# Last attention of a four-block model: the work after its last step moved into its last 28 steps, and the last chunk cut in two sequences

**Profile.** The page is one execution under the profiler, slowest core; times in us unless marked ns, Lnnn a source line. Parts: engine busy times, 40 slices in busy tenths (PEclk is TensorE's granted clock), DMA queues, the critical chain, the costliest instruction groups (busy, mean ns, idle before and its releaser), DMA issues. The chain is left out here.

```text
span 825.0 us, 12506 instructions
## 1 busy us (share of the span) xinstructions
PE 614.5 (74%) x3780; PEld 400.6 (49%) x3781; DVE 498.3 (60%) x1247; ACT 284.3 (34%) x556; POOL 311.5 (38%) x343
## 2 busy tenths in 40 slices
PE   3662699992756789911599999977989899655993
PEld 1362477661545657710365656643234433453762
DVE  5767343333997544349867767679878860554432
ACT  2412133334632133320222212225177886411331
POOL 1000477772000057665889860216201010003772
PEclk9865699997796789965699999989599999956997
DMA  5980111125701021130000000009923400010124
GB/s 184 357 259 0 29 51 51 52 51 181 269 0 52 1 39 52 48 109 0 1 0 1 1 1 1 0 1 199 261 42 59 62 3 2 1 51 23 52 51 125
DMA packets 58401, 56.17 MB, mean 68 GB/s; under 512 B 8880, under 2 KB 48336, under 8 KB 57968
## 3 DMA queue, kind: packets, MB, share of 16 engines
q1 hardware_dynamic: 52880, 44.41, 19.2%
q0 software_dynamic: 5472, 11.15, 5.1%
HBM read 39.03 MB, written 16.32 MB: 67 GB/s over the span
## 5 line engine op out<-in xcount | busy, mean ns | idle before, releaser
L477 POOL DMA_INDIRECT xs<-x_rows_dram,row_in x85 | 81.8, 963 | 278.5 <-DVE row_in L1492 246.9
L486 POOL DMA_INDIRECT y_rows<-ys,row_out x85 | 84.1, 989 | 40.4 <-issue 20.7
L896 PE MATMUL psum<-ident,xn 128*128 128x128 f32 x128 | 29.8, 382 | 81.3 <-DVE xn L1363 81.2
L1867 DVE TENSOR_REDUCE tops<-psum 128x4 f32<-128x1024 f32 x64 | 75.6, 1219 | 20.3 <-PE psum L1226 20.3
L845 ACT ACTIVATE w<-psum 128x512 f32<-128x512 f32 x128 | 73.4, 597 | 29.7 <-PE psum L1247 27.3
L1572 DVE TENSOR_TENSOR hid<-psum,b_all 128x512 f32<-128x512 f32 x62 | 42.9, 692 | 60.0 <-PE psum L995 53.8
L702 ACT ACTIVATE xst<-psum 128x128 f32<-128x128 f32 x85 | 23.6, 278 | 144.5 <-PE psum L985 144.5
L995 PE MATMUL psum<-w_a,xst 128*128 x124 | 68.0, 635 | 4.7 <-issue 3.4
L1011 PE MATMUL psum<-w_a,hidt 128*128 x496 | 65.8, 276 | 0.0
L896 PEld LDWEIGHTS psum<-ident,xn 128*128 128x128 f32 x128 | 21.9, 202 | 88.5 <-DVE xn L1363 67.2
L813 ACT ACTIVATE hid<-psum 128x512 f32<-128x512 f32 x48 | 28.7, 597 | 104.4 <-PE psum L1133 102.4
(11 more groups left out here) (293 smaller groups left out, 1219.2 us busy)
## 6 DMA issues: line engine op xcount, KB each, us to landing
w_a<-in_L_ffn_W SPq DMA_DIRECT2D x2, 2048.0 KB, 9.7
b_all<-in_L_ffn_b SPq DMA_DIRECT2D x2, 2048.0 KB, 19.5
x_rows_dram<-xn SPq DMA_DIRECT2D x12, 256.0 KB, 2.4
buf_a<-y_rows SPq DMA_DIRECT2D x12, 256.0 KB, 4.0
w_b<-q_dram SPq DMA_DIRECT2D x16, 192.0 KB, 4.1
w_b<-k_dram SPq DMA_DIRECT2D x16, 192.0 KB, 5.4
w_b<-in_L_ffn_W SPq DMA_DIRECT2D x1, 2048.0 KB, 15.2
q_dram<-buf_a SPq DMA_DIRECT2D x4, 384.0 KB, 6.5
```

The lines of the kernel that those rows point to most:

```text
L477: gp.indirect_dma_start(out=xs[:, j % 4, :], out_offset=None, in_=x_rows_dram[:, :], in_offset=bass.IndirectOffsetOnAxis(ap=row_in[:, j:j ...
L486: gp.indirect_dma_start(out=y_rows[:, :], out_offset=bass.IndirectOffsetOnAxis(ap=row_out[:, j:j + 1], axis=0), in_=ys[:, j % 4, :], in_of ...
L896: last = pe.transpose(bank(xt_bank(n, c), j * P, (j + 1) * P), xn[:, TPC * c + j, :], ident[:])
L1867: v.tensor_reduce(tops[:, s % 2, :].rearrange("p (z t) -> p z t", z=2)[:, :, 2 * h:2 * h + 2], psum[:, b:b + 2, :].rearrange("p z (t k) -> ...
```

**Old kernel.**

- median of 3 executions: 826.45 us (825.61 to 831.11)
- the profiled execution's own time: 826.71 us
- its span in the trace: 825.0 us
- TensorE products busy: 614.5 us (74%)
- TensorE weight loads busy: 400.6 us (49%)
- VectorE busy: 498.3 us (60%)
- ScalarE busy: 284.3 us (34%)
- GpSimd busy: 311.5 us (38%)
- steps 100 to 127: about 680.7 to 706.8 us in the span
- last step's end to the first read of the logits: 707.13 to 734.32 us

**Computes.**

```python
attn = jnp.einsum('bhqd,bhkd->bhqk', q, k) * scale      # 16 heads of depth 8
attn = jax.nn.softmax(attn, axis=-1)
out = jnp.einsum('bhqk,bhkd->bhqd', attn, v)
out = out.transpose(0, 2, 1, 3).reshape(B, L, C)
return out @ proj_w.T + proj_b
...
x = x + _L3_attn_ref(_layernorm(x, axis=-1), ...)
x = x + _L3_ffn_ref(_layernorm(x, axis=-1), ...)         # starts with x @ Wr + br and an argmax over 8 experts
```

**Change tried.** The unread products of steps 100 to 128 go. The 16 tiles are cut into five units, of 4, 4, 4, 2 and 2 tiles. For the first four, transposition, projection and sum stand inside steps 101 to 123; for the first three, norm, second transposition and logits stand there too. The copies out of PSUM and the sums of these units are on VectorE in one fixed order, between its divisions; the copies were on ScalarE. The bias is added to x earlier, between VectorE's maxima. The reciprocal root of the variance is a power on GpSimd, unit by unit, in place of a root on ScalarE and a reciprocal on VectorE. The last unit, the last sequence, runs after the last step. The diff, cut to its core:

```diff
+        POW = (4, 5, 7)
...
+        UNITS7 = ((0, 4), (4, 8), (8, 12), (12, 14), (14, 16))
+
+        def tiles_of(n, c):
+
+            if c is None:
+                return 0, NTILE
+            return UNITS7[c] if n == 7 else (TPC * c, TPC * (c + 1))
...
         def pool_rstd(gp, n, c):
-            i = slice(TPC * c, TPC * (c + 1))
+            lo, hi = tiles_of(n, c)
             gp.wait_ge(S("var"), norm_no(n, c=c))
-            gp.tensor_tensor(lnt[:, 5, i], lnt[:, 6, i], minus_half[:], ALU.pow).then_inc(S("sd"), 1)
+            gp.tensor_tensor(lnt[:, 5, lo:hi], lnt[:, 6, lo:hi], minus_half[:, 0:hi - lo], ALU.pow).then_inc(S("sd"), 1)
 
...
+            for u in range(len(UNITS7)):
+                pool_rstd(gp, 7, u)
...
-            act_norm(act, n)
+            if n != 7:
+                act_norm(act, n)
...
-            for c in range(NCH):
-                act_xt(act, n, c)
+            if n != 7:
+                for c in range(NCH):
+                    act_xt(act, n, c)
...
-        def act_proj6(act):
-            for c in range(NCH):
-                act.wait_ge(S("ot_ps6"), c + 1)
-                act.activation(buf_a[:, chunk_cols(c)], bank(c % 2), ACT.Copy).then_inc(S("ot6"), 1)
...
-            pe_route(pe, n, wr[cfg["r"]])
+            if n != 7:
+                pe_route(pe, n, wr[cfg["r"]])
...
+            def turn_out(u):
+
+                lo, hi = UNITS7[u]
+                pe.wait_ge(S("o6"), hi)
+                if u >= 1:
+                    pe.wait_ge(S("ot6"), u)
+                for j in range(hi - lo):
+                    last = pe.transpose(bank(0, j * P, (j + 1) * P), xn[:, lo + j, :], ident[:])
+                last.then_inc(S("ot_ps6"), 1)
+
+            def project(u):
+                lo, hi = UNITS7[u]
+                pe.wait_ge(S("ot6"), u + 1)
+                if u >= 1:
+                    pe.wait_ge(S("x_done"), 6 * NCH + u)
+                for j in range(hi - lo):
+                    last = pe.matmul(bank(2, j * P, (j + 1) * P), buf_a[:, tile_cols(lo + j)], w_p6, start=True, stop=True)
+                last.then_inc(S("proj_ps6"), 1)
+
+            def logits(u):
+                lo, hi = UNITS7[u]
+                pe.wait_ge(S("xt"), xt_no(7, u))
+                for i in range(lo, hi):
+                    last = pe.matmul(bank(3, 2 * P + i * E, 2 * P + (i + 1) * E), xt[:, tile_cols(i)], wr[3][:],
+                                     start=True, stop=True)
+                if u + 1 == len(UNITS7):
+                    last.then_inc(S("logit_ps"), 1)
+
+            def beside(n):
+
+                if n == 100:
+                    pe.wait_ge(S("max6"), NB * PAIRS)
+                if n in (101, 104, 109, 121):
+                    turn_out((101, 104, 109, 121).index(n))
+                if n in (103, 106, 111, 123):
+                    project((103, 106, 111, 123).index(n))
+                if n in (112, 116, 120):
+                    pe_xt(pe, 7, (112, 116, 120).index(n))
+                if n in (114, 118, 122):
+                    logits((114, 118, 122).index(n))
...
-                if n == 2 * (NB * PAIRS - AHEAD) + 4:
-                    pe.wait_ge(S("max6"), NB * PAIRS)
-                if n >= 2 * (NB * PAIRS - AHEAD) + 4:
-                    keep_busy(pe, n % 4, 1)
+                beside(n)
             for kt in range(2):
                 weigh(4 * NB - 1, kt)
+            pe_xt(pe, 7, 3)
             back(2 * NB - 1)
-            pe.wait_ge(S("max6"), NB * PAIRS)
-
-            for c in range(NCH):
-                pe.wait_ge(S("o6"), 4 * c + 4)
-                if c >= 2:
-                    pe.wait_ge(S("ot6"), c - 1)
-                for j in range(TPC):
-                    last = pe.transpose(bank(c % 2, j * P, (j + 1) * P), xn[:, TPC * c + j, :], ident[:])
-                last.then_inc(S("ot_ps6"), 1)
-                pe.wait_ge(S("ot6"), c + 1)
-                if c >= 2:
-                    pe.wait_ge(S("x_done"), 6 * NCH + c - 1)
-                for j in range(TPC):
-                    last = pe.matmul(bank(2 + c % 2, j * P, (j + 1) * P), buf_a[:, tile_cols(TPC * c + j)], w_p6,
-                                     start=True, stop=True)
-                last.then_inc(S("proj_ps6"), 1)
+            turn_out(4)
+            project(4)
+            logits(3)
+            pe_xt(pe, 7, 4)
+            logits(4)
...
             v.wait_ge(S("sd"), norm_no(n, tag, c or 0))
-            if n not in (4, 5):
+            if n not in POW:
                 ch.link(v.reciprocal(lnt[:, 5, first:end], lnt[:, 7, first:end]))
...
+            def proj_bias(c):
+                rows = x_sb[:, TPC * c:TPC * (c + 1), :]
+                ch(v.tensor_tensor(rows, rows, pb6.rearrange("p (o d) -> p o d", o=1).to_broadcast([P, TPC, D]), ALU.add))
+
+            def take_out(u):
+                lo, hi = UNITS7[u]
+                v.wait_ge(S("ot_ps6"), u + 1)
+                v.tensor_copy(buf_a[:, lo * P:hi * P], bank(0, 0, (hi - lo) * P)).then_inc(S("ot6"), 1)
+
+            def add(u):
+                lo, hi = UNITS7[u]
+                rows = x_sb[:, lo:hi, :].rearrange("p i d -> p (i d)")
+                ch.wait()
+                v.wait_ge(S("proj_ps6"), u + 1)
+                v.tensor_tensor(rows, rows, bank(2, 0, (hi - lo) * P), ALU.add).then_inc(S("x_done"), 1)
+                v.wait_ge(S("x_done"), 6 * NCH + u + 1)
+                dve_stats(v, ch, 7, u, stats, x_rows)
+
+            def var(u):
+                dve_var(v, ch, 7, stats, c=u)
+
+            def norm(u):
+                dve_norm(v, ch, 7, x_rows, "xn", c=u)
+
+            def take_xt(u):
+                lo, hi = UNITS7[u]
+                v.wait_ge(S("xt_ps"), xt_no(7, u))
+                v.tensor_copy(xt[:, lo * P:hi * P], bank(1, 0, (hi - lo) * P)).then_inc(S("xt"), 1)
+
+            ch.wait()
             for j in range(NB * PAIRS):
                 tallest(j)
                 if j >= AHEAD + 8 and (j - AHEAD - 8) % 4 == 0:
                     divide((j - AHEAD - 8) // 4)
-            for half in range((NB * PAIRS - AHEAD - 9) // 4 + 1, 2 * NB):
-                divide(half)
-            for c in range(NCH):
-                v.wait_ge(S("proj_ps6"), c + 1)
-                ch.link(v.tensor_tensor(x_chunk(c), x_chunk(c), bank(2 + c % 2), ALU.add))
-                rows = x_sb[:, TPC * c:TPC * (c + 1), :]
-                v.tensor_tensor(rows, rows, pb6.rearrange("p (o d) -> p o d", o=1).to_broadcast([P, TPC, D]), ALU.add)\
-                    .then_inc(S("x_done"), 1)
-                v.wait_ge(S("x_done"), 6 * NCH + c + 1)
-                dve_next(v, ch, 7, c)
+                if j in (22, 30, 38, 46):
+                    proj_bias((22, 30, 38, 46).index(j))
+            divide(10)
+            take_out(0)
+            divide(11)
+            add(0)
+            take_out(1)
+            var(0)
+            add(1)
+            norm(0)
+            var(1)
+            take_out(2)
+            divide(12)
+            add(2)
+            norm(1)
+            take_xt(0)
+            var(2)
+            take_xt(1)
+            norm(2)
+            divide(13)
+            take_xt(2)
+            take_out(3)
+            add(3)
+            var(3)
+            divide(14)
+            norm(3)
+            divide(15)
+            take_out(4)
+            take_xt(3)
+            add(4)
+            var(4)
+            norm(4)
+            take_xt(4)
```

More of the change, by code:

```diff
@@ L312, in xn_no @@
         def xn_no(n, c):
-            return 4 * NTILE + TPC * (NORMS.index((n, c)) + 1) if n in (4, 5) else NTILE * n + TPC * (c + 1)
+            return 4 * NTILE + TPC * (NORMS.index((n, c)) + 1) if n in (4, 5) else NTILE * n + tiles_of(n, c)[1]
         def xt_no(n, c):
@@ L461, in _ @@
             for c in range(NCH):
-                sp.wait_ge(S("x_done"), 7 * NCH + c + 1)
+                sp.wait_ge(S("x_done"), 6 * NCH + len(UNITS7) + c + 1)
                 sp.dma_start(out_flat[:, TPC * c:TPC * (c + 1), :], x_sb[:, TPC * c:TPC * (c + 1), :])\
@@ L624, in xt_bank @@
         def xt_bank(n, c):
-            return 2 if n == 5 else 6 if n == 4 and c >= 2 else c % 2
+            return 2 if n == 5 else 6 if n == 4 and c >= 2 else 1 if n == 7 else c % 2
         def act_norm(act, n, tag="x", c=None):
@@ L880, in _ @@
             act_block6(act)
-            act_proj6(act)
             act_moe(act, 7)
@@ L892, in pe_xt @@
             pe.wait_ge(S("xn"), xn_no(n, c))
-            if c >= 2 and n not in (4, 5):
+            if n == 7 and c >= 1:
+                pe.wait_ge(S("xt"), NCH * n + c)
+            elif c >= 2 and n not in (4, 5):
                 pe.wait_ge(S("xt"), NCH * n + c - 1)
-            for j in range(TPC):
-                last = pe.transpose(bank(xt_bank(n, c), j * P, (j + 1) * P), xn[:, TPC * c + j, :], ident[:])
+            lo, hi = tiles_of(n, c)
+            for j in range(hi - lo):
```

(16 more changed lines are left out.)

**Outcome.** The edit saved 1.0% of the run time.

The change takes 821.59 us (median of 7 executions, 817.34 to 822.41) against 831.11 us of the kernel before on the same chip (median of 7, 825.61 to 831.65). The ratio is 0.9898, with a 95% interval of 0.9873 to 0.9923: faster by 1.0%, or 9.5 us between the two medians, where about 16 us were forecast. The profiled execution took 822.41 us; its span in the trace is 820.6 us, against 825.0 us before.

The account below looks back on a forecast made before the run. It took TensorE to bound the last 28 attention steps, with a poorly filled 27.2 us stage after them. 17.2 us less there and 1 back made about 16: 826.45 becomes 810 us, range 804 to 816.

Parts of the forecast that it names:

- The stage behind: After the last step: two tiles remain, a chain of about 20 links at 0.5 us, 10 us instead of 27.2.
- its sum for the steps: In the last 28 attention steps: up to 3.6 us saved on TensorE, that and 1 us more given back.
- The swap of products: In the steps: some 52 added products, about 7.5 us, replace 11.1 us of unread ones; up to 3.6 us less.
- The waits: In the steps: 3.6 us and 1 us more given back for TensorE waiting on VectorE and for moved bias sums.
- the rival that was named: In the steps: TensorE's waits drop its clock to 0.50, 25 us of work nearly doubles, about 834 us; slower had 0.02.
- The level: Whole kernel: the starting time of 826.45 us, from which about 16 us were taken to reach 810.

**Why the prediction was right in its direction and wrong in its size.**

**The main cause of the outcome.** Two stretches matter: the steps, from step 101 to the start of the last 16 weighted sums, and the stage behind them, from there to the first read of the logits. The stage behind shrank as forecast, and that is the whole gain: from 27.19 us to 11.52 us in one profiled execution of the change and 10.64 us in another. The step of the forecast that failed is its sum for the steps. They were to grow by 1 us; they grew by 3.3 us (26.68 to 29.94) where TensorE's clock held, and by 10.7 us (to 37.38) where it fell to 0.50 half way through. So the change is worth 13.3 us in an execution that keeps its clock and 5.0 us in one that doesn't. Only two executions have a trace. Of eleven, five had the mean clock of the one seen falling (0.849 to 0.851) and six that of the one seen holding (0.858 to 0.861), and by this sign, which is not a proof, five lost the clock in the steps. In the first seven it was four, which makes an estimate of 13.3 - 4/7 x 8.3 = 8.6 us, where 8.3 us is the cost of a fall; the two means measured there lie 8.9 us apart (829.2 and 820.4 us).

**The stage behind: right.** An estimate of 20 links at 0.5 us, 10 us in all, met 10.64 us with the clock at 1.00 in the steps and 11.52 us after a fall. The chain of waits of the first has 22 links of 0.07 to 1.11 us, so the count and the mean were right and not only the total.

**The swap of products: the term that was mis-sized.** The forecast set 52 new products at 4.6 us for 32, or 7.5 us, against 11.1 us of unread ones, and so counted TensorE 3.6 us shorter in the steps. But the row that gave 4.6 us for 32 was of 16 products: a float32 product stands in the trace as two instructions. In the steps of the execution that kept its clock, these are the groups put in, with the weight loads (PEld) of one of them:

```profile
L1306 PE MATMUL psum<-att,buf_a 128*128 128x128 f32 x28 | 4.1, 286 | 0.0
...
L1313 PE MATMUL psum<-wr,xt 128*128 128x8 f32 x24 | 3.2, 259 | 0.7 <-DVE xt L1951 0.7
...
L1313 PEld LDWEIGHTS psum<-wr,xt 128*128 128x128 f32 x24 | 2.9, 191 | 2.0 <-DVE xt L1951 1.2 <-issue 0.8
...
L1297 PE MATMUL psum<-ident,xn 128*128 128x128 f32 x14 | 2.4, 285 | 0.0
...
L907 PE MATMUL psum<-ident,xn 128*128 128x128 f32 x12 | 2.0, 286 | 0.0
```

The 52 products are 78 instructions and take 11.7 us; the group of unread products in the same stretch of the kernel before was 10.7 us. By these groups, which overlap with their neighbours, the swap cost 1.0 us. By TensorE's whole busy time in the steps it cost 1.5 us (26.68 us before, 17.33 + 10.86 = 28.19 us after), instead of saving 3.6. The logits were the dearest for what they do: 12 tiles of 8 columns took 3.2 us, with weight loads busy for 2.9 us.

**The waits: allowed for, and set too high.** The forecast gave back 4.6 us for TensorE waiting on VectorE's fixed order of work and for the bias sums. The waits in the steps of the same execution, by what TensorE waited for (us, times, longest):

```profile
PE psum L1259 <- ACT w L854: 0.9, 2, 0.7
PE psum L1313 <- DVE xt L1951: 0.7, 1, 0.7
PE psum L1272 <- ACT w L854: 0.2, 1, 0.2
```

That is 1.8 us, and only 0.7 of it for VectorE; the rest is for ScalarE's exponentials. With the 1.5 us of busy time it makes the 3.3 us by which the steps grew with the clock held. So the allowance was 2.8 us too large and hid more than half of the 5.1 us by which the swap was set wrong, which is luck. What the bias sums moved ahead cost can't be told: the two changed executions came to step 101 at 680.64 and 685.08 us, the kernel before at 680.45 us.

**The clock: the rival that was named came in part.** The strongest way to the other side was a fall of the clock in the steps, priced at some 24 us and 834 us in all, because all 25 us of work were taken to double. The sum itself had no term for it. It came in one of the two profiled executions (in five of eleven by the mean clock), but only for the last 18.4 us of the steps, and cost 8.3 us (48.90 us from step 101 to the first read of the logits, against 40.58 us). It was put down to TensorE's waits, and these aren't needed for it. With those waits filled with unread products TensorE was busy 18.35 of 18.38 us, and the clock fell in the profiled execution all the same. The kernel before without its unread products held 1.00 with 2.07 us idle in 20.20.

What lets it fall stays open. Two executions of the very same change, alike to 0.06 us in the 18.9 us before, went different ways, so work and waits in the steps don't decide it alone; they differed in when they came there (680.64 and 685.08 us). The Trainium skill says of the gate, in "TensorE: Matmul & The Clock Gate", Part 1, that its window is "free-running" and that the point at which the clock rises therefore varies from run to run of the same kernel. It says so of the rise; here it is a fall that comes at 699.6 us in one trace and not before the last step in the other.

The logits' products are under suspicion, and no more. In both traces that show the fall, of the change and of the change with its waits filled, it comes behind the first of their groups in the steps and before the second. All four traces of the changed kernel and its variants that came to step 101 early (678.62 to 680.64 us) fit: the clock fell in the two with the logits in the steps, and held in the two without them, one of which had unread products of 128 columns in their place. The two that came late (685.08 and 685.09 us) kept the clock, with the logits and with unread products of 8 columns in the steps. One trace of each kernel is no proof: an early one with products of 8 columns that are not the logits is missing, so few columns can't be told from the rest that moved with the logits.

**The size that was forecast was there to be had.** With the logits of the first three units put behind the last step the time is 812.11 us, ratio 0.9805 (0.9774 to 0.9837). In its profiled execution, which kept the clock, the steps take 26.56 us, as 3.2 us of products and a wait of 0.7 us left them, and the stage behind, which has idle time for TensorE between its links, still takes 10.76 us.

**The filler was itself a cost.** With the 29 unread products taken out of the kernel before and nothing put in, the time is 819.55 us, ratio 0.9904 (0.9869 to 0.9939): the steps fall from 26.68 to 20.20 us and the clock holds in them. The forecast counted those products as 11.1 us of TensorE's time, to be traded for the moved ones. Taken out alone they gave 6.5 us, a quarter of the steps, and left TensorE waiting for 2.07 us. The moved work then put 9.7 us back (20.20 to 29.94 us with the clock held), more than their removal had won; the change gains because the stage behind gave up 16.6 us for it.

**The level.** The forecast started from a median of 826.45 us. The kernel before, executed seven times, spreads from 825.61 to 831.65 us, and the time at which step 101 is reached differed by up to 6.5 us (678.62 to 685.09 us) between the profiled executions, in code that is the same in all but the bias sums. A range in absolute time has to carry that. The seven lie in two groups, three of 825.61 to 826.78 us and four of 831.11 to 831.65 us; the profiled execution, of 826.71 us, is of the lower. If the upper group came late to step 101, as the changed execution that held its clock did, like stands against like: a mean of 822.1 us against 826.3 (4.2 us) in early executions, which by their mean clock lost it in the steps, and 818.1 against 831.4 (13.4 us) in late ones, which held it. That agrees roughly with the 5.0 and 13.3 us of the traces, but no trace of the upper group is there to show it.

**What to carry to other kernels.**

Price moved work by what its instructions cost on the engine that sets the pace, and count how many instructions of the trace make one operation; unread products in a bound stretch are part of its length, and taking them out is a gain of its own. Put small products, dear by their weight loads, where the engine waits between the links of a chain, not into the stretch that it bounds. Where a stretch may cross from one level of the clock to the other, look at more than one execution before giving it a single time: here the same code took 29.9 or 37.4 us.

**What the runs showed of the hardware that was not expected.**

- TensorE's clock fell from 1.00 to 0.50 right behind a stretch in which it was busy 18.35 of 18.38 us, in 3.00 us in which it was busy throughout, and held at 1.00 in another kernel's stretch with 2.07 us idle in 20.20.
- The same kernel kept the clock in one execution and lost it in another, and the one that lost time in earlier stages was the shorter at the end (816.6 against 820.6 us).
- Four float32 products of 8 columns took 0.99 us on the chain, four of 128 columns 1.09 us.
